# Eight cores, four layers: paired maxima in attention, slot states by a scan, larger row loads, products of zeros, new instruction orders

### Which function is being tuned?

```python
def _gsa_recurrence(q, k, v, s, g, scale):      # H=4 heads, 64 slots each
    def step(carry, inp):
        hk, hv = carry
        q_t, k_t, v_t, s_t, g_t = inp
        ge = jnp.exp(g_t)
        hk = hk * ge[:, :, None, :] + k_t[..., :, None] * s_t[..., None, :]
        logits = jnp.einsum('bhk,bhkm->bhm', q_t * scale, hk)
        p = jax.nn.softmax(logits, axis=-1)
        hv = hv * ge[..., :, None] + s_t[..., :, None] * v_t[..., None, :]
        o_t = jnp.einsum('bhm,bhmv->bhv', p, hv)
        return ((hk, hv), o_t)
...
def _L1_attn_ref(X, W_qkv, b_qkv, W_out, b_out):  # 16 heads of 8
    qkv = (jnp.einsum('bse,ef->bsf', X, W_qkv) + b_qkv).reshape(B, S, NUM_HEADS, 3 * QKV_DIM)
    q, k, v = jnp.split(qkv, 3, axis=-1)
    attn = jnp.einsum('bqhd,bkhd->bhqk', q, k) / jnp.sqrt(jnp.float32(QKV_DIM))
    attn = jax.nn.softmax(attn, axis=-1)
    out = jnp.einsum('bhqk,bkhd->bqhd', attn, v).reshape(B, S, NUM_HEADS * QKV_DIM)
    return jnp.einsum('bse,ef->bsf', out, W_out) + b_out
...
x = x + _layernorm(_L0_attn_ref(_layernorm(x)))   # gated slots: layer g
x = x + _layernorm(_L0_ffn_ref(_layernorm(x)))    # mixture of experts: layer m
x = x + _layernorm(_L1_attn_ref(_layernorm(x)))   # softmax attention: layer s
x = x + _layernorm(_L1_ffn_ref(_layernorm(x)))    # channel mix: layer c
```

### What does the change do?

The change does five things.

- Softmax attention, step a: one step fills two banks (both heads of a pair), and one VectorE reduction of 128 x 2 x 512 gives two maxima. 64 reductions take the place of 128.
- Rows of q and k are stored half by half in the layout in which they are read, and loaded by 4 transfers of 256 KB for each half in place of 8 of 128 KB.
- Gated slots, step S: ScalarE copies what U computed to SBUF with the chunks innermost, and VectorE carries the state by `tensor_tensor_scan` (one for the keys, two for the values) in place of one copy, 12 small steps and three products with the decay for each sequence. The copies in step H are split between ScalarE and VectorE, and `exp` of the negated sums goes straight to `write`.
- `x0.fill0`, `x0.fill1` and `x0.fill2` each put two bf16 products of zeros (128x128 by 128x512) in TensorE's list, whose result nobody reads: one after `g1.pt0`, two ahead of `c1.k`.
- The lists of sync, scalar, tensor and vector steps have a new order and new banks.

```diff
@@ -26,80 +26,71 @@
     "sync": """
-        x0.load x1.load g0.load s0.load c0.load m0.hot m0.load s0.sp s0.lr0 s0.lr1 s0.ms0 s0.ml0 s0.ms1 s0.ml1 s1.sp
-        s1.lr0 s0.ms2 s0.ml2 s0.ms3 s0.ml3 s1.lr1 s1.ms0 s1.ml0 s1.ms1 s1.ml1 s1.ms2 s1.ml2 s1.ms3 s1.ml3 c0.out
-        c1.out c0.end""",
+        x0.load x1.load g0.load s0.load c0.load m0.hot m0.load s0.sp0 s0.sp1 s0.lr0 s0.lr1 s0.ms0 s0.ml0 s0.ms1 s0.ml1
+        s1.sp0 s1.sp1 s1.lr0 s0.ms2 s0.ml2 s0.ms3 s0.ml3 s1.lr1 s1.ms0 s1.ml0 s1.ms1 s1.ml1 s1.ms2 s1.ml2 s1.ms3
+        s1.ml3 c0.out c1.out c0.end""",
     "gpsimd": """
...
-        x0.warm g0.xt@0 g0.vf0@2 c0.set@1 g0.vf1@4 g0.k@0 g1.xt@1 g0.q@6 g1.vf0@2 g1.q@7 g0.kt@6 g0.G0@4 g0.G1@5
-        g1.k@1 g0.D@0 g0.U@6 g1.vf1@4 g0.A0@2 g0.A1@0 g0.st0@6 g0.H@7 g0.st1@2 g0.L0@3 g0.L1@7 g1.G0@6 g1.G1@0 g1.A0@4
...
-        s1.b22@4 s1.b23@6 s1.o6 s1.o7 s1.b24@0 s1.b25@4 s1.b26@6 s1.o8@2 s1.o9 s1.b27@0 s1.b28@4 s1.b29@6 s1.o10
-        s1.o11 s1.b30@0 s1.b31@4 s1.o12@6 s1.o13 s1.o14 s1.o15 s1.ot1@7 c0.xt@0 s1.ot2@1 s1.ot3@4 s1.at@1 s1.y@5
-        c0.k@4 c0.v@3 c0.r@2 c1.xt@2 c1.k@7 c1.r@6 c1.v@7""",
+        x0.warm g0.xt@0 g0.vf0@2 c0.set@1 g0.vf1@4 g1.xt@0 g0.q@6 g0.G0@7 g0.k@2 g0.D@3 g1.q@6 g1.vf0@4 g0.A0@0
+        g0.G1@2 g0.A1@6 g0.kt@3 g0.U@2 g1.vf1@0 g0.st0@6 g0.H@7 g0.L0@6 g0.L1@7 g1.k@6 g1.G0@4 g0.st1@5 g1.D@0 g1.G1@1
+        g0.pt0@7 g1.kt@4 g0.pt1@1 g1.A0@2 g1.A1@6 g0.B0@2 g0.B1@0 g1.U@4 g0.o0@6 g1.H@7 g0.o1@6 g1.L0@2 g1.L1@3
+        g1.st0@0 g1.st1@1 g0.ont@4 g0.y@2 m0.set@5 g1.pt0@4 x0.fill0@7 g1.pt1@7 g1.B0@2 g1.B1@0 g1.o0@6 g1.o1@7
...
+        s1.o7 s1.o8@2 s1.b24@0 s1.b25@4 s1.b26@6 s1.o9 s1.o10 s1.ot1@3 s1.b27@0 s1.b28@4 s1.b29@6 s1.o11 s1.b30@0
+        s1.b31@4 s1.o12@3 s1.o13 s1.o14 s1.o15 c0.xt@6 s1.ot2@7 s1.ot3@0 s1.at@7 s1.y@1 c0.r@0 c0.k@4 c0.v@5 c1.xt@4
+        x0.fill1@2 x0.fill2@2 c1.k@2 c1.r@3 c1.v@2""",
...
     "vector": """
-        g0.set x0.set g0.ni g0.si g1.ni g1.si g0.wo g0.zf0 g0.zf1 g0.gl g0.qs g0.ks g1.qs s0.set g0.wr0 g0.wr1 g1.ks
-        g1.zf0 g0.S g0.mA0 g0.mA1 g1.zf1 g1.gl g0.dL0 g0.dL1 g0.pk0 g1.wr0 g1.wr1 g0.pk1 g0.mB0 g1.mA0 g1.S g0.mB1
...
+        g0.set x0.set g0.ni g0.si g1.ni g1.si g0.zf0 g0.zf1 g0.gl g0.qs g0.ks g1.qs g0.wr0 g0.wr1 g0.wo g0.mA0 g0.mA1
+        g0.S0 g0.H g1.zf0 g1.zf1 g0.dL0 g1.gl g0.dL1 g0.pk0 g0.pk1 g1.ks g0.S1 g1.mA0 g1.wr0 g1.wr1 g1.mA1 g0.mB0
+        g0.mB1 g1.S0 g0.to0 g1.H g0.to1 g1.S1 g0.so g1.dL0 g1.dL1 g0.no g1.pk0 g1.pk1 g0.ao g1.mB0 m0.ni g1.mB1 m0.si
...
+        m1.bo8 m1.bo9 s0.v m1.hi5 m1.hi6 s0.a0 s0.a1 s0.a2 s0.a3 s0.a4 s0.a5 s0.a6 s0.a7 m1.hi7 m1.bo10 s0.a8 m1.bo11
+        m1.bo12 m1.hi8 m1.hi9 s0.mx0 m1.hi10 m1.hi11 s0.a9 s0.a10 m1.hi12 s0.a11 s0.a12 m1.no s0.a13 s0.a14 s0.a15
+        m1.ao s1.ni s0.a16 s0.mx1 s1.si s0.a17 s0.a18 s0.a19 s0.a20 s1.ql s1.kl s0.a21 s1.v s0.a22 s0.a23 s0.ot0
+        s0.a24 s0.a25 s0.mx2 s0.a26 s0.a27 s0.a28 s0.a29 s0.a30 s0.a31 s1.a0 s1.a1 s1.a2 s1.a3 c0.set s0.mx3 s1.a4
...
 }
@@ -253,9 +244,11 @@
...
     c.spare = sb("spare", [P, 1])
+    c.nothing = sb("nothing", [P, P], BF16)
     c.x_loaded = [sem(f"x{g}_loaded") for g in range(c.groups)]
...
     c.ident_bf_ready = sem("ident_bf_ready")
+    c.nothing_set = sem("nothing_set")
     psum = ctx.enter_context(nc.psum_tensor("psum", [P, BANKS, 512], F32))
...
@@ -276,11 +269,18 @@
...
         dve.wait_ge(c.consts, CONSTS)
+        dve.memset(c.nothing[:, :], 0.0).then_inc(c.nothing_set, 1)
         dve.tensor_copy(c.ident_bf[:, :], c.ident[:, :]).then_inc(c.ident_bf_ready, 1)
...
 
-
+        if name == "fill":
+            unread = c.banks.claim(pe, "x", name, n, g, c.nothing_set, 1)
+            pe.wait_ge(c.nothing_set, 1)
+            zeros = c.nothing[:, :].unsqueeze(1).broadcast_to([P, TILES, P])
+            for _ in range(2):
+                pe.matmul(unread, c.nothing[:, :], zeros, start=True, stop=True)
+            return
         pe.wait_ge(c.ident_bf_ready, 1)
...
@@ -789,8 +789,9 @@
...
     SCALE = float(DH) ** -0.5
-    A_N = H * TILES
+    A_N = HALF * TILES
     QUAD_ROWS = 4 * TILES
+    QUAD_STEPS = 2 * TILES
     B_N = H * TILES // 2
...
...
@@ -852,24 +853,25 @@
...
             for i, part in enumerate(("q", "k")):
-                sp.wait_ge(taken[part], g + 1)
-                sp.dma_start(parts_dram[g, i].rearrange("a c t -> c a t"), parts[:, i, :, :].bitcast(F32)).then_inc(parts_stored, 16)
+                sp.wait_ge((upper, taken)[n][part], g + 1)
+                to = (q_dram[g, :, n].rearrange("e d p t -> e (d p) t"),
+                      k_dram[g, :, :, n].rearrange("e d p t -> (e d) p t"))[i]
+                sp.dma_start(to, parts[:, i, n, :].bitcast(F32)).then_inc(parts_stored, 16)
         if name == "lr":
...
             sp.wait_ge(rows_set, (1, 3, 4)[slot])
-            sp.wait_ge(parts_stored, 32 * (g + 1))
+            sp.wait_ge(parts_stored, 16 * 2 * PARTS * (g + 1))
             if half >= SLOTS:
                 sp.wait_ge(b_filled, B_N // 2 * (half - SLOTS + 1))
-            pairs = slice(n * HALF_PAIRS * SEQ, (n + 1) * HALF_PAIRS * SEQ)
-            q_src, k_src = (parts_dram[g, i].rearrange("a (e d p) t -> e d a (p t)", e=2, d=DH) for i in range(2))
-            of_part = [DH, PARTS, HALF_PAIRS * SEQ]
+            of_half = slice(n * HALF_PAIRS * SEQ, (n + 1) * HALF_PAIRS * SEQ)
             for e in range(2):
-                for a in range(PARTS):
-                    rows = slice(e * PAIR + a * PARTS * DH, e * PAIR + (a + 1) * PARTS * DH)
-                    sp.dma_start(q_rows[slot][rows, :, :].bitcast(F32).rearrange("r p t -> r (p t)"),
-                                 q_src[e, :, a, pairs].unsqueeze(1).broadcast_to(of_part)).then_inc(rows_loaded[slot], 16)
-                    sp.dma_start(k_rows[slot][rows, :, :].bitcast(F32).rearrange("r p t -> r (p t)"),
-                                 k_src[e, :, :, pairs]).then_inc(rows_loaded[slot], 16)
+                rows = slice(e * PAIR, e * PAIR + PRODUCTS)
+                q_src = q_dram[g, e].rearrange("a d p t -> (a d) (p t)")[:, of_half]
+                k_src = k_dram[g, e].rearrange("d b p t -> (d b) (p t)")[:, of_half]
+                sp.dma_start(q_rows[slot][rows, :, :].bitcast(F32).rearrange("r p t -> r (p t)"),
+                             q_src.unsqueeze(1).broadcast_to([PARTS * DH, PARTS, HALF_PAIRS * SEQ])).then_inc(rows_loaded[slot], 16)
+                sp.dma_start(k_rows[slot][rows, :, :].bitcast(F32).rearrange("r p t -> r (p t)"),
+                             k_src.unsqueeze(0).broadcast_to([PARTS, DH * PARTS, HALF_PAIRS * SEQ])).then_inc(rows_loaded[slot], 16)
         if name == "ms":
...
...
@@ -940,8 +942,8 @@
...
     def tensor(pe, name, n, g):
-        def claim():
-            return c.banks.claim(pe, "s", name, n, g, taken[name], per_seq[name] * g + n + 1)
+        def claim(pair=False):
+            return c.banks.claim(pe, "s", name, n, g, taken[name], per_seq[name] * g + n + 1, pair=pair)
 
...
@@ -964,17 +966,21 @@
...
 
-            pair, j, e = n // (2 * TILES), n % (2 * TILES) // 2, n % 2
+            pair, j = n // TILES, n % TILES
             half = 2 * g + pair // HALF_PAIRS
-            if pair % HALF_PAIRS == 0 and j == 0 and e == 0:
-                pe.wait_ge(rows_loaded[half % SLOTS], 16 * 4 * PARTS * (half // SLOTS + 1))
-            rows = slice(e * PAIR, e * PAIR + ZEROS_END)
-            pe.matmul(claim(), q_rows[half % SLOTS][rows, pair % HALF_PAIRS, j * P:(j + 1) * P],
-                      k_rows[half % SLOTS][rows, pair % HALF_PAIRS, :], start=True, stop=True).then_inc(filled[name], 1)
+            if pair % HALF_PAIRS == 0 and j == 0:
+                pe.wait_ge(rows_loaded[half % SLOTS], 16 * 2 * PARTS * (half // SLOTS + 1))
+            ps = claim(pair=True)
+            for e in range(2):
+                rows = slice(e * PAIR, e * PAIR + ZEROS_END)
+                mm = pe.matmul(ps[:, e, :], q_rows[half % SLOTS][rows, pair % HALF_PAIRS, j * P:(j + 1) * P],
+                               k_rows[half % SLOTS][rows, pair % HALF_PAIRS, :], start=True, stop=True)
+            mm.then_inc(filled[name], 1)
         if name == "mx":
 
-            pe.wait_ge(taken["a"], A_N * g + QUAD_ROWS * (n + 1))
-            pe.transpose(claim()[0:QUAD_ROWS, 0:P], maxima[:, g % 2, QUAD_ROWS * n:QUAD_ROWS * (n + 1)], c.ident[:, :]).then_inc(filled[name], 1)
+            pe.wait_ge(taken["a"], A_N * g + QUAD_STEPS * (n + 1))
+            pe.transpose(claim()[0:QUAD_ROWS, 0:P], maxima[:, g % 2, n].rearrange("p e r -> p (e r)"), c.ident[:, :])\
+              .then_inc(filled[name], 1)
         if name == "b":
...
@@ -1062,8 +1068,7 @@
...
             dve.wait_ge(filled["a"], A_N * g + n + 1)
-            column = n // QUAD_ROWS * QUAD_ROWS + n % 2 * 2 * TILES + n % QUAD_ROWS // 2
-            dve.tensor_reduce(maxima[:, g % 2, column:column + 1], c.banks.at("s", "a", n, g), AX.X, ALU.max)\
```

(125 more changed lines are left out.)

91 lines of the change are left out of this document (35 added, 56 removed).

### What does the profiler show before the change?

One profiled execution on the slowest core, in us unless ns is written; L12 is line 12 of the kernel. 1 busy time (PEld: TensorE's weight loads), 2 busy tenths in 40 slices (PEclk: granted clock), 3 DMA queues, 4 the chain that ended last, 5 costly groups with the idle time before them and its releaser, 6 DMA issues.

```text
span 317.7 us, 5497 instructions; the slowest of 8 cores (313.6 to 317.7 us)
## 1 busy us (share of the span) xinstructions
PE 265.6 (84%) x2014; PEld 148.0 (47%) x2014; DVE 235.9 (74%) x620; ACT 158.7 (50%) x226; POOL 56.3 (18%) x52
## 2 busy tenths in 40 slices
PE   5568799987599999987999967889999999997270
PEld 1235568866254765633664643332433434434250
DVE  4626878689568577785659989897997998655664
ACT  1279773143067156343533165273775768994140
POOL 2760000121501010159940011000000000110211
PEclk9989987599799799997999985997998999999956
DMA  5306520000000000000554000333041000000011
GB/s 121 86 7 119 124 79 3 2 2 3 0 2 0 2 0 1 0 1 2 171 117 110 1 5 0 121 79 74 4 102 38 6 0 4 6 2 0 1 34 33
DMA packets 14471, 11.63 MB, mean 37 GB/s; under 512 B 5086, under 2 KB 12849, under 8 KB 13932
## 3 DMA queue, kind: packets, MB, share of 16 engines
q1 hardware_dynamic: 14444, 11.28, 14.4%
HBM read 8.43 MB, written 2.75 MB: 35 GB/s over the span
## 4 chain that ended last, share of the span: by engine, by line
PE 64%; DVE 20%; ACT 5%; issue 4%; SPq 3%; POOL 1%; DMA 1%; DVEq 0%; POOLq 0%; ACTq 0%
PE psum L666 15%; DVE sa_maxima L1066 8%; PE psum L686 8%; PE psum L1002 8%; PE psum L988 5%; PE psum L972 5%; PE psum L674 2%; SPq L359 2%; ACT sa_probs L930 2%; DVE sa_xn L219 1%; PE psum L1407 1%; PE psum L1339 1%; PE psum L955 1%; PE psum L1347 1%; PE psum L1417 1%
## 5 line engine op out<-in xcount | busy, mean ns | idle before, releaser
L1066 DVE TENSOR_REDUCE sa_maxima<-psum 128x1 f32<-128x512 f32 x128 | 79.4, 679 | 6.7 <-PE psum L972 6.5
L930 ACT ACTIVATE sa_probs<-psum 128x1024 f32<-128x1024 f32 x64 | 62.1, 1026 | 20.1 <-PE psum L988 19.8
L666 PE MATMUL psum<-me_xn_t,weights_up 128*128 128x512 f32 (+1 forms) x104 | 52.6, 638 | 0.7 <-ACT me_xn_t L610 0.7
L988 PE MATMUL psum<-sa_q_rows,sa_k_rows 64*128 64x512 f32 x128 | 31.0, 487 | 9.6 <-DVE sa_maxima L1066 5.0
L1002 PE MATMUL psum<-sa_probs,sa_v_one 128*32 128x512 f32 x256 | 34.0, 640 | 0.1
L622 ACT ACTIVATE me_first<-psum,weights_up_bias 128x512 f32<-128x512 f32 (+1 forms) x26 | 17.6, 685 | 31.5 <-PE psum L666 26.6
L972 PE MATMUL psum<-sa_k_rows,sa_q_rows 62*128 62x512 f32 x128 | 32.9, 472 | 0.5 <-DVE sa_maxima L1066 0.2
L666 PEld LDWEIGHTS psum<-me_xn_t,weights_up 128*128 128x128 f32 (+1 forms) x104 | 18.6, 197 | 19.9 <-issue 15.8
L686 PEld LDWEIGHTS psum<-weights_down,me_hidden 128*128 128x128 f32 (+1 forms) x208 | 25.7, 197 | 4.6 <-issue 3.6
L753 DVE SCALAR_TENSOR_TENSOR me_both<-psum,weights_up_bias,me_first 128x512 f32<-128x512 f32 (+1 forms) x26 | 20.0, 781 | 9.8 <-PE psum L666 4.6
L988 PEld LDWEIGHTS psum<-sa_q_rows,sa_k_rows 64*128 64x128 f32 x128 | 13.3, 192 | 29.4 <-ACT sa_probs L930 10.3
(11 more groups left out here) (248 smaller groups left out, 401.7 us busy)
## 6 DMA issues: line engine op xcount, KB each, us to landing
parts_scratch<-sa_parts SPq DMA_DIRECT2D x4, 512.0 KB, 3.1
sa_q_rows<-parts_scratch SPq DMA_DIRECT2D x16, 128.0 KB
sa_k_rows<-parts_scratch SPq DMA_DIRECT2D x16, 128.0 KB
weights_up<-in_L_ffn_w SPq DMA_DIRECT2D x2, 704.0 KB
weights_down<-in_L_ffn_w SPq DMA_DIRECT2D x1, 704.0 KB
x_res<-in_L_attn_x SPq DMA_DIRECT2D x2, 256.0 KB, 4.3
out<-x_res SPq DMA_DIRECT2D x2, 256.0 KB, 2.3
sa_q_rows<-max_scratch SPq DMA_DIRECT2D x16, 8.0 KB
```

The costliest lines, as they stand in the source:

```text
L666: pe.matmul(ps[0:size[n], :], up[k][:, n * P:n * P + size[n]], xn_t[:, g % 2, :], start=True, stop=True)\
L930: act.activation(probs[:, unit % UNITS, n % 2 * 2:n % 2 * 2 + 2, n % 4 // 2, :], c.banks.pair_at("s", "b", n, g), ACT.Exp)\
L988: mm = pe.matmul(ps[:, e, :], k_rows[half % SLOTS][rows, pair % HALF_PAIRS, kb * P:(kb + 1) * P], q_rows[half % SLOTS][rows, pair % HALF_P ...
L1066: dve.tensor_reduce(maxima[:, g % 2, column:column + 1], c.banks.at("s", "a", n, g), AX.X, ALU.max)\
```

### How fast was the old version?

| what | value |
|---|---|
| time, median of 3 runs | 319.18 us (318.41 to 320.48) |
| profiled execution, its time | 319.4 us |
| profiled execution, span of the slowest core | 317.7 us |
| spans of the 8 cores | 313.6 to 317.7 us |
| TensorE (PE) busy | 265.6 us, 84% |
| VectorE (DVE) busy | 235.9 us, 74% |
| ScalarE (ACT) busy | 158.7 us, 50% |
| GpSimd (POOL) busy | 56.3 us, 18% |
| chain that ended last | PE 64%, DVE 20%, ACT 5%, issue 4% |

### What was expected?

The prediction took TensorE and VectorE together to set the span, both nearly full in softmax attention. It summed 319.2 - 5 (maxima) - 2.5 (slots) - 0.5 (zero products) = 311.2 us, range 304 to 318.

### Faster or slower?

Run time went up by 15.3%.

The changed kernel takes 367.5 us (367.3 to 372.9) against 318.8 us: 1.153 times as long, interval 1.145 to 1.161. The forecast was 311.2 us. The profiled execution took 367.3 us, its slowest core 365.4 us; PE (TensorE) was busy for 269.4 us, DVE (VectorE) for 232.3 us. The kernel before was measured again beside the experiments, and beside two of them about half of its cores ran at a granted clock near 0.85 where they have 0.92 otherwise (331.8 us), so these two are set beside the 336.1 us of the kernel that they edit.

What follows compares the result with a forecast made beforehand.

Steps and rivals of the forecast that it cites:

- The step that failed first: Transfers of q and k rows: loads were overlapped with the experts and move the same bytes, so 0 us.
- The second step that failed: New orders of the step lists: counted as no more than what makes the other gains usable, no time of their own.
- The scan and the early state: Gated slots: a ScalarE copy and a scan of 512 release step H about 2.5 us sooner; 2.5 us gained.
- The paired maxima: Softmax attention, step a: 64 paired reductions save 8.5 us of VectorE against 128 single ones; 5 us counted.
- The prediction's strongest rival: Softmax attention: paired banks starve TensorE, 0.2 us more waiting per paired step, 13 us against 8, 324 us; slower: chance 0.10.
- The zero products: Ahead of the last channel mix: they may lift a granted clock of 0.77, worth 0.5 us.

### Why was the prediction wrong?

The forecast was 311.2 us, faster than the 318.8 us of the kernel before; the changed kernel took 367.5 us.

**Main cause.** The new stores of q and the new loads of k's rows put a dimension of 2 outermost, and such a transfer kept only 2 of the 16 DMA engines at work for most of its time (a busy share of 0.14 to 0.17 and 53 to 58 GB/s, where the old row loads had 0.51 at 112 GB/s). TensorE waited 45.6 us for transfers in the changed kernel and 1.7 us for the same kinds in the kernel before. With the same layout and bytes, but those transfers cut in two so that 64 and 16 stood outermost, the kernel took 336.1 us in place of 367.5 us. With the new transfers alone put into the kernel before, it took 349.2 us in place of 319.5 us (one run). So they cost some 30 of the 48.7 us.

The Trainium skill states the rule on its page "DMA: Bandwidth & Descriptors", in the section "Why a DMA increments its semaphore by 16 and not by 1": the slowest dimension of each access pattern that isn't 1 decides, and the transfer runs on the largest count up to 16 that divides both. The table in the section "Rules for kernel authors" adds that a leading broadcast of c copies confines a transfer to at most c engines. By that rule the q stores get 2, the k row loads 2 and the old row loads 8, and the trace agrees, with 2.2, 2.7 and 8.2 engines' worth of share.

**The step that failed first.** The prediction said that the row loads were overlapped with the experts, that they move the same bytes, and so count 0. The bytes were the same; the shape wasn't, and the forecast gave neither the stores nor the loads a time of their own. The overlap was finite as well: before, the stores were issued at 150.4 us and TensorE came to the first scores at 167.4 us, 17.0 us later. After, the last store was issued at 156.2 us, TensorE came to the scores at 163.5 us, and the rows of k held it until 185.4 us. A slow transfer also delays the small ones behind it: the 16 KB of maxima, issued at 244.8 us right after the row loads, landed 12.0 us later, and TensorE stood still for 17.6 us.

**The second step that failed.** The new orders were counted as no more than what makes the other gains usable. With neither pairs nor new transfers the kernel took 342.8 us, 24.3 us more than before (ratio 1.074). The scan, the split of step H and the zero products are still in it, and no run has the orders alone; that the orders carry most of it is read from the waits and the clock, not shown by a run. 17.8 us of TensorE's waits in that kernel are for transfers: its list comes to the first scores before the rows have landed (7.8 us; 8.4 us after the stores were issued, where the old list left 17.0 us), and it asks for maxima whose store was issued just behind the row loads (10.0 us, where it was 1.7 us). Another loss begins in the first 40 us. The stretches there, first of the kernel before, then of the changed one, then of the one at 342.8 us (busy us of PE first, granted clock third from the end):

```profile
20.00:24.00 4.00, 1.54 (x5) 0.60 (x4) 1.41 (x2) 3.95 (x6) 1.12 (x3) 1.00 0.08 17
24.00:32.00 8.00, 7.20 (x61) 4.59 (x63) 5.04 (x10) 7.51 (x15) 0.00 (x0) 1.00 0.66 125
```

```profile
20.00:24.00 4.00, 0.08 (x2) 0.06 (x1) 1.42 (x2) 3.94 (x5) 0.51 (x3) 0.78 0.16 24
24.00:32.00 8.00, 8.00 (x22) 5.41 (x23) 1.37 (x2) 3.52 (x8) 0.00 (x0) 0.50 0.83 203
```

```profile
20.00:24.00 4.00, 1.87 (x3) 0.82 (x4) 1.91 (x2) 3.48 (x4) 0.52 (x3) 0.87 0.16 26
24.00:32.00 8.00, 8.00 (x24) 5.44 (x22) 1.43 (x3) 3.73 (x9) 0.00 (x0) 0.50 0.89 201
```

In the changed kernel TensorE has nothing to do from 20 to 24 us (it waits 3.9 us for the gates' logarithms; in the third kernel 4.1 us), is then granted 0.50, which is 1.2 GHz, and works through 8 us at that level; before, it kept 1.00 (2.4 GHz). From 24 to 32 us the granted clock was 0.50 to 0.58 in the profile of each kernel with the new lists, and 1.00 in those of the kernel before and of the kernels with its lists and the new transfers or the pairs alone. Step U of the first sequence starts at 39.3 us instead of 31.3 us. By the stores of q and k, 4 us of this are left (154.4 us against 150.4 us).

**The scan and the early state: the mechanism held, the gain was lost.** The forecast was that step H (which turns the carried key states for the next products) starts about 2.5 us sooner after step U (what each chunk adds to the state). U ended at 32.7 us and H began at 36.8 us before, 4.1 us; now they are 40.8 and 42.75 us, 1.95 us: 2.1 us gained. A scan of 512 took 1.22 us, at the upper bound of 1.2 us that was given. But the 8 us by which U came late swallow it.

**The paired maxima: the price held, the saving was mis-sized.** A reduction of 1024 took 1220 ns, where 1225 ns was forecast. But the forecast of 8.5 us saved on VectorE set 64 of them against 128 x 679 ns = 86.9 us, and the 128 reductions, whose records overlap, kept VectorE busy for 79.4 us; that fell to 75.4 us, by 4.0 us. The 5 us of gain in time did not show: with the pairs split again in the new lists, the kernel took 335.1 us against 336.1 us with the wide transfers, and 342.8 us against 339.7 us with the old ones, so the pairs gave nothing in the first case and 3 us in the second. Dropped into the old lists, with banks given out anew, they cost 18.6 us (337.2 us against 318.5 us). The prediction's strongest rival was that TensorE finds no free bank while VectorE holds two, ending at 324 us. With the pairs in the old lists TensorE did wait more for banks, but for those that the exponentials hold (9.9 us against 2.3 us) and less for those of the maxima (2.8 us against 5.2 us); these waits do not add up to 18.6 us, and my choice of banks has an unknown part in it. Neither kind of wait made the changed kernel slow: there TensorE's steps a and b waited 4.8 us for banks of the maxima and 4.9 us for those of the exponentials.

**The zero products.** The 0.5 us that they were to give stays open. Ahead of the last channel mix they fill 1.7 of a gap of 2.2 us that was there before; the two matmuls behind them took 1.1 us in the changed kernel's profile, but 2.05 us in that of the kernel at 336.1 us and in that of the kernel before.

**What stays open.** How the 17 us that remain at 336.1 us divide among start, waits for transfers (11.9 us of them against 1.7 us) and clock. Putting 12 expert steps ahead of the first scores took the wait for the rows away and gained nothing (341.0 us, at a mean clock of 0.86 to 0.90 against 0.89 to 0.92), as 7.7 us of waits for reductions came in its place. So TensorE's waits for transfers there can't simply be added up as loss. Nor did a run take the scan and the zero products out of the new lists.

### What carries over to other kernels?

When a transfer is reshaped, read the outermost count of both its sides before the bytes or the number of transfers: here stores and row loads with a count of 2 in front cost 31 us, and cutting the same transfers in two gave it back. Check it in the profile by the DMA share while only those transfers run. And when a list of steps is replaced, price it by the slack that each transfer had in the old one: here 17.0 us from store to first use, of which the new list left 8.4 us, and TensorE waited 17.8 us for transfers that were as before.

### What did the runs show of the hardware?

- A transfer with 2 outermost moved 53 to 58 GB/s at 0.14 to 0.17 share, with two packets in flight most of the time; row loads with 8 outermost moved 112 GB/s at 0.51, with 16 133 GB/s at 0.97.
- A packet of 8 KB of the row loads took 0.31 us (median) with two engines at work, 0.63 us with eight and 0.93 us with sixteen.
- A store of 16 KB issued right behind narrow row loads landed after 12.0 us; another, issued 4.8 us after such loads, after 8.1 us; the median was 1.4 us. Behind wide row loads no such store needed more than 6.2 us.
- A store of 256 KB with 16 outermost landed 12.6 us after its issue behind two stores with 2 outermost; with these cut in two, no store needed more than 3.6 us.
- TensorE was granted 0.50 through 15 us in which it did nothing (170 to 185 us), and still 0.50 in the 3 us after it began again; the mean clock of the cores was 0.91 to 0.93 before and 0.86 to 0.87 after.
